# Rotation and gate products on GpSimd, earlier query loads and direct first chunks in an attention and experts layer on eight cores

**Trace summary.** One profiled execution on the slowest core, in us unless ns is written; L12 is line 12 of the kernel. 1 busy time (PEld: TensorE's weight loads), 2 busy tenths in 40 slices (PEclk: granted clock), 3 DMA queues, 4 the chain that ended last, 5 costly groups with the idle time before them and its releaser, 6 DMA issues.

```text
span 3666.0 us, 62638 instructions; the slowest of 8 cores (3625.9 to 3666.0 us)
## 1 busy us (share of the span) xinstructions
PE 2757.1 (75%) x14384; PEld 1296.3 (35%) x14384; DVE 1990.2 (54%) x2511; ACT 1773.8 (48%) x3677; POOL 237.1 (6%) x209
## 2 busy tenths in 40 slices
PE   3466667885888887888888777888887798877764
PEld 1234434332333343343333433433333333333321
DVE  4222246654766655666656546666665576554443
ACT  0122322353555554555555545655555576555543
POOL 0000000044000000000000000000000001001111
PEclk8788889898999998999999989999999999988877
DMA  9555422313222223222222312222222001111223
GB/s 151 115 118 126 99 80 91 99 45 78 53 38 52 57 72 71 47 62 47 39 57 51 76 45 57 61 47 39 57 51 59 24 24 37 53 58 63 77 87 108
DMA packets 105148, 244.65 MB, mean 67 GB/s; under 512 B 16100, under 2 KB 66180, under 8 KB 98052
## 3 DMA queue, kind: packets, MB, share of 16 engines
q0 software_dynamic: 18864, 82.85, 14.4%
q1 hardware_dynamic: 85972, 157.81, 13.4%
HBM read 273.64 MB, written 48.91 MB: 88 GB/s over the span
## 4 chain that ended last, share of the span: by engine, by line
PE 56%; DVE 17%; issue 11%; DMA 6%; ACT 5%; POOL 2%; SPq 1%; DVEq 1%; another core or an unknown queue 0%; ACTq 0%; POOLq 0%
PE AUX L447 12%; PE CTX L582 11%; PE S L563 10%; DVE MX L626 9%; PE AUX L516 8%; PE AUX L521 4%; PE AUX L534 3%; PE AUX L529 3%; ACT P L885 2%; DMA QP<-q_d 2%; PE AUX L540 2%; DVE CXB L686 2%; DMA XT<-xbf_d 1%; POOL XN L1069 1%; DVE XN L757 1%
## 5 line engine op out<-in xcount | busy, mean ns | idle before, releaser
L626 DVE TENSOR_REDUCE MX<-AUX 128x2 f32<-128x1024 f32 (+2 forms) x1200 | 1338.6, 1137 | 573.9 <-PE AUX L447 400.7
L885 ACT ACTIVATE P<-S 128x512 bf16<-128x512 f32 (+9 forms) x2560 | 1256.3, 534 | 654.8 <-PE S L563 380.5
L582 PE MATMUL CTX<-P,VP 128*128 128x512 bf16 (+9 forms) x2560 | 927.0, 364 | 374.1 <-ACT P L885 228.7
L447 PE MATMUL AUX<-KP,QP 128*128 128x512 bf16 (+2 forms) x2400 | 734.6, 381 | 335.1 <-DVE MX L626 128.4
L563 PE MATMUL S<-QP,KP 128*128 128x512 bf16 (+9 forms) x2560 | 928.0, 365 | 4.9 <-ACT P L885 0.7
L582 PEld LDWEIGHTS CTX<-P,VP 128*128 128x128 bf16 x2560 | 255.6, 100 | 747.8 <-issue 575.9
L447 PEld LDWEIGHTS AUX<-KP,QP 128*128 128x128 bf16 x2400 | 189.7, 99 | 723.1 <-issue 685.6
L563 PEld LDWEIGHTS S<-QP,KP 128*128 128x128 bf16 x2560 | 254.2, 99 | 289.2 <-issue 73.6
L849 ACT ACTIVATE EO<-AUX,BKQ 128x512 bf16<-128x512 f32 (+1 forms) x168 | 104.5, 673 | 439.6 <-PE AUX L516 430.0
L671 DVE TENSOR_TENSOR T<-EO,TAB 128x1024 bf16<-128x1024 bf16 x80 | 55.3, 691 | 436.9 <-ACT EO L849 436.6
L516 PE MATMUL AUX<-XT,WK 128*128 128x512 bf16 x768 | 199.7, 420 | 90.2 <-DMA XT<-xbf_d 55.2
(11 more groups left out here) (90 smaller groups left out, 1846.8 us busy)
## 6 DMA issues: line engine op xcount, KB each, us to landing
XT<-xbf_d SPq DMA_DIRECT2D x46, 1024.0 KB, 5.7
FW<-gu POOLq DMA_DIRECT2D x64, 512.0 KB, 5.2
TAB<-tab SPq DMA_DIRECT2D x48, 384.0 KB, 6.6
FW<-dn POOLq DMA_DIRECT2D x32, 512.0 KB, 5.1
XN<-x SPq DMA_DIRECT2D x32, 512.0 KB, 4.1
out<-XN SPq DMA_DIRECT2D x32, 512.0 KB, 2.9
KP<-ST SPq DMA_DIRECT2D x192, 64.0 KB, 2.0
QP<-q_d SPq DMA_DIRECT2D x32, 260.0 KB
```

What stands on the lines that cost most here:

```text
L447: i = e.matmul(aux[:, 512 * hh:512 * hh + cols], qp[:, qbuf(s), h, 128 * qt:128 * (qt + 1)], kp[:, n % NSLOT, h, 0:cols], start=True, stop ...
L582: e.matmul(CTX[:, c0:nq], vp[:, n % NSLOT, kt % 4, VO[h]:VO[h] + 128], P[t % 3][:, c0:nq], start=first, stop=last).then_inc(s_pv, 1)
L626: e.tensor_reduce(mx[:, m, 2 * p:2 * p + 2, qt, c], aux[:, :].rearrange("p (b n) -> p b n", b=2)[:, :, 0:cols], axis=AX.X, op=ALU.max).the ...
L885: e.activation(P[t % 3][:, c0:nq], S2[t % 3][:, c0:nq], AF.Exp, scale=0.125).then_inc(s_exp, 1)
```

**Starting point.**

| | before |
|---|---|
| time, median of 3 runs | 3663.51 us |
| profiled execution: time, span of its slowest core | 3667.69 us, 3666.0 us |
| busy PE, DVE, ACT, POOL | 2757.1, 1990.2, 1773.8, 237.1 us |
| chain that ended last | PE 56%, DVE 17%, issue 11%, DMA 6%, ACT 5% |
| granted TensorE clock, that core | 0.914 of full speed |

**Computes.**

```
Q, K, V = x @ Wq + bq, x @ Wk + bk, x @ Wv + bv
qe, qo = Q[..., ::2], Q[..., 1::2]                 # K alike, over all 1024 columns
Q = concat([qe*cos - qo*sin, qe*sin - qo*cos], -1)
... 16 heads of 64
scores = where(causal, -inf, Q @ K.T)
h = layernorm(x + (softmax(scores / 8) @ V) @ Wo + bo)
... the 2 of 8 experts of a token, for the first 2048 tokens' rows (M = 2048)
gate, up = min(h @ Wg + bg, 7), clip(h @ Wu + bu, -7, 7)
y = sum over experts of weight * ((up + 1) * gate * sigmoid(1.702 * gate) @ Wd + bd)
out = layernorm(h + y)
```

**Patch.** GpSimd takes the rotations from the sixth on, in three instructions instead of four, and the products of the gate; the evacuated halves (EO) have two buffers. Queries are loaded after the superblock before last begins. Chunks 2 and 3 are cast from the input straight to XT, and the copies in memory (`xbf_d`) are made later. K, Q, B and O units are cut in two parts. The side rows are transposed on TensorE (unit T, evacuated by ScalarE) instead of by way of memory. The table of maxima MX is bf16.

```diff
-    PARTS = {"K": 1, "Q": 1, "Q2": 1, "V": 1, "B": 1, "O": 1, "G": 1, "D": 1, "S1": 1, "M": 1}
+    PARTS = {"K": 2, "Q": 2, "Q2": 1, "V": 1, "B": 2, "O": 2, "G": 1, "D": 1, "T": 1, "S1": 1, "M": 1}
...
-                        items.append((share, 8 if x.kind in ("K", "Q", "O", "B") else 4, (x, p, parts)))
+                        items.append((share, 1 if x.kind == "T" else 4, (x, p, parts)))
...
-    EO = sb("EO", [128, 1024], BF16)
+    EOS = [sb(f"EO{i}", [128, 1024], BF16) for i in range(2)]
...
-    MX = sb("MX", [128, 3 * 128], F32)
+    MX = sb("MX", [128, 3 * 128], BF16)
...
+        if x.kind == "T":
+
+            e.wait_ge(s_hb, x.a + 1)
+            for k in range(8):
+                i = e.matmul(aux[:, 128 * k:128 * (k + 1)], H1[:, 1024 * x.a + 128 * k:1024 * x.a + 128 * (k + 1)],
+                             IDENT[:, :], start=True, stop=True)
...
-    def dve_rope(e, x):
+    def rotate(e, x):
...
-        t2 = T[:, 0:2 * nq]
-        e.tensor_tensor(t2, EO[:, 0:2 * nq], tab[:, 0:2 * nq], ALU.mult).then_inc(s_rope, 1)
-        e.wait_ge(s_rope, 4 * r + 1)
-        e.tensor_tensor(st[:, 0:nq], t2[:, 0:nq], t2[:, nq:2 * nq], ALU.subtract).then_inc(s_rope, 1)
-        e.wait_ge(s_rope, 4 * r + 2)
-        e.tensor_tensor(t2, EO[:, 0:2 * nq], tab[:, nq:3 * nq], ALU.mult).then_inc(s_rope, 1)
-        e.wait_ge(s_rope, 4 * r + 3)
-        e.tensor_tensor(st[:, nq:2 * nq], t2[:, 0:nq], t2[:, nq:2 * nq], ALU.subtract).then_inc(s_rope, 1)
+            e.wait_ge(s_rope, 3 * r)
+        even, odd = (EOS[r % 2][:, nq * i:nq * (i + 1)].unsqueeze(1).to_broadcast([128, 2, nq]) for i in range(2))
+        st2, t2 = (a[:, 0:2 * nq].rearrange("p (a c) -> p a c", a=2) for a in (st, T))
+        tab2 = [tab[:, nq * i:nq * (i + 2)].rearrange("p (a c) -> p a c", a=2) for i in range(2)]
+        e.tensor_tensor(st2, even, tab2[0], ALU.mult).then_inc(s_rope, 1)
+        e.tensor_tensor(t2, odd, tab2[1], ALU.mult).then_inc(s_rope, 1)
+        e.wait_ge(s_rope, 3 * r + 2)
+        e.tensor_tensor(st2, st2, t2, ALU.subtract).then_inc(s_rope, 1)
...
-        e.tensor_scalar(U1, U1, -7.0, None, ALU.max).then_inc(s_gu, 1)
-
-    def dve_glu_tail(e, x):
+
+    def pool_glu(e, x):
+        e.wait_ge(s_gu, 2 * x.i + 2)
+        e.tensor_scalar(U1, U1, -7.0, 1.0, ALU.max, ALU.add).then_inc(s_up, 1)
         e.wait_ge(s_sg, 2 * x.i + 2)
         e.tensor_tensor(GL, SG[:, :], G1, ALU.mult).then_inc(s_gl, 1)
...
             for x in rope_at.get(k, ()):
-                dve_rope(e, x)
+                if x.rope < 5:
+                    rotate(e, x)
...
-        xcast(2)
         e.dma_start(WQ[0][:, :], io["wq"][0]).then_inc(s_wq[0], 16)
         e.dma_start(XQ, io["xqT"]).then_inc(s_xq, 16)
-        xcast(3)
+        for n in range(2, 4):
+            e.wait_ge(s_u, od.find[("V", n - 2, 1, 0, 0)].u + 1)
+            e.dma_start(XT[n - 2][:, :], io["x0T"][n]).then_inc(s_xs[n], 16)
         pool_weights(e, 1)
-        xcast(0)
-        xcast(1)
+        for i in range(4):
+            xcast(i)
...
         for k in range(len(od.slots)):
+            for x in rope_at.get(k, ()):
+                if x.rope >= 5:
+                    rotate(e, x)
+            for x in tail_at.get(k, ()):
+                pool_glu(e, x)
...
-                at(od.begin[s - 1] + 1, "q", s)
+                at(od.begin[s - 2] + 1, "q", s)
```

More of the change, by code:

```diff
@@ L169, in build @@
             if m == 0:
-                longs += [(0.25, Unit("O", 3, 0)), (0.3, Unit("O", 3, 1))]
+                longs += [(0.25, Unit("O", 3, 0)), (0.3, Unit("O", 3, 1)), (0.6, Unit("T", 0)), (0.62, Unit("T", 1))]
             else:
@@ L279, in build_program @@
     ctxs_d = dram("ctxs_d", [8, 128, 256], BF16)
-    h1_d = dram("h1_d", [NQ2, D], BF16)
     def sb(name, shape, dt):
@@ L295, in build_program @@
     TAB = [sb(f"TAB{i}", [128, 1536], BF16) for i in range(2)]
-    TABQ = sb("TABQ", [128, 768], BF16)
     P = [sb(f"P{i}", [128, 512], BF16) for i in range(3)]
-    EO = sb("EO", [128, 1024], BF16)
+    EOS = [sb(f"EO{i}", [128, 1024], BF16) for i in range(2)]
     T = sb("T", [128, 1024], BF16)
@@ L328, in build_program @@
     XQ, H1T = HB[:, 0:2048], HB[:, 0:2048]
+    H1 = HB[:, 2048:4096]
+    TABQ = HB[:, 3072:3840]
     BVB, INTT, CXS = HB[:, 2048:3072], HB[:, 2048:4096], HB[:, 2048:4096]
@@ L354, in build_program @@
     s_wo = sem("wo_ld")
-    s_xs = [sem(f"xt_first{i}") for i in range(2)]
+    s_xs = [sem(f"xt_first{i}") for i in range(4)]
     s_xt = [sem(f"xt{i}") for i in range(2)]
@@ L366, in build_program @@
     s_fw = [sem(f"fw{i}") for i in range(4)]
-    s_h1d, s_h1t = sem("h1_st"), sem("h1_t")
+    s_hb, s_h1t = sem("h1_bf"), sem("h1_t")
     s_dnb = [sem(f"dnb{i}") for i in range(2)]
@@ L385, in build_program @@
     s_lse = sem("ln_sum")
-    s_lg = sem("ln_gate")
+    s_lg, s_up = sem("ln_gate"), sem("up_bounded")
     s_xb, s_dt, s_dm = sem("xbias"), sem("down_bias_part"), sem("down_bias")
@@ L413, in pe_bank @@
         elif y.kind == "G":
-            e.wait_ge(s_gu, 3 * y.i + 2)
+            e.wait_ge(s_gu, 2 * y.i + 2)
         elif y.kind == "D":
@@ L420, in pe_bank @@
             e.wait_ge(s_row, y.i + 1)
+        elif y.kind == "T":
+            e.wait_ge(s_h1t, y.i + 1)
         else:
@@ L424, in pe_x @@
     def pe_x(e, n):
-        if n < 2:
+        if n < 4:
             e.wait_ge(s_xs[n], 16)
         else:
-            e.wait_ge(s_xt[n % 2], 16 * (n // 2))
+            e.wait_ge(s_xt[n % 2], 16 * (n // 2 - 1))
     def s1_cols(x):
@@ L489, in pe_waits @@
             e.wait_ge(s_fw[pc % 4], 16 * (pc // 4 + 1))
-            e.wait_ge(s_h1t, 128)
+            e.wait_ge(s_h1t, 2)
         else:
@@ L504, in pe_unit @@
             pe_turn(e, x)
+            return
+        if x.kind == "T":
[3 more added lines that the diff above has]
+                             IDENT[:, :], start=True, stop=True)
+            i.then_inc(s_u, 1)
             return
@@ L618, in build_program @@
     ffn_slot = last_d.slot + LAG
+    side_o = od.find[("O", 3, 1, 0, 0)]
     def dve_max(e, x):
@@ L668, in dve_rope @@
         if r > 0:
-            e.wait_ge(s_rope, 4 * r)
-        t2 = T[:, 0:2 * nq]
-        e.tensor_tensor(t2, EO[:, 0:2 * nq], tab[:, 0:2 * nq], ALU.mult).then_inc(s_rope, 1)
-        e.wait_ge(s_rope, 4 * r + 1)
-        e.tensor_tensor(st[:, 0:nq], t2[:, 0:nq], t2[:, nq:2 * nq], ALU.subtract).then_inc(s_rope, 1)
-        e.wait_ge(s_rope, 4 * r + 2)
-        e.tensor_tensor(t2, EO[:, 0:2 * nq], tab[:, nq:3 * nq], ALU.mult).then_inc(s_rope, 1)
-        e.wait_ge(s_rope, 4 * r + 3)
-        e.tensor_tensor(st[:, nq:2 * nq], t2[:, 0:nq], t2[:, nq:2 * nq], ALU.subtract).then_inc(s_rope, 1)
+            e.wait_ge(s_rope, 3 * r)
[6 more added lines that the diff above has]
+        e.tensor_tensor(st2, st2, t2, ALU.subtract).then_inc(s_rope, 1)
     def dve_copy(e, t):
@@ L711, in dve_glu @@
         e.tensor_scalar(U1, aux[:, 512:768], BGU[:, col + 8:col + 9], 7.0, ALU.add, ALU.min).then_inc(s_gu, 1)
-        e.wait_ge(s_gu, 3 * x.i + 2)
-        e.tensor_scalar(U1, U1, -7.0, None, ALU.max).then_inc(s_gu, 1)
-    def dve_glu_tail(e, x):
+    def pool_glu(e, x):
+        e.wait_ge(s_gu, 2 * x.i + 2)
+        e.tensor_scalar(U1, U1, -7.0, 1.0, ALU.max, ALU.add).then_inc(s_up, 1)
         e.wait_ge(s_sg, 2 * x.i + 2)
@@ L721, in dve_glu_tail @@
             e.wait_ge(s_u, od.find[("D", x.a - 1, 3, 0, 0)].u + 1)
-        e.scalar_tensor_tensor(INTT[:, 256 * x.b:256 * (x.b + 1)], U1, 1.0, GL,
-                               ALU.add, ALU.mult).then_inc(s_int, 1)
+        e.wait_ge(s_up, x.i + 1)
+        e.tensor_tensor(INTT[:, 256 * x.b:256 * (x.b + 1)], U1, GL, ALU.mult).then_inc(s_int, 1)
     def dve_down(e, x):
@@ L799, in vector_program @@
                 dve_copy(e, copy_at[k])
-            for x in tail_at.get(k, ()):
-                dve_glu_tail(e, x)
             for x in norm_at.get(k, ()):
@@ L817, in vector_program @@
             for x in rope_at.get(k, ()):
-                dve_rope(e, x)
+                if x.rope < 5:
+                    rotate(e, x)
             for x in scale_at.get(k, ()):
                 dve_scale(e, x)
+            if k == side_o.slot + 5:
+                e.wait_ge(s_u, side_o.u + 1)
+                for u in range(2):
+                    e.wait_ge(s_on, u + 1)
+                    e.tensor_copy(H1[:, 1024 * u:1024 * (u + 1)],
+                                  ACC[:, 1024 * u:1024 * (u + 1)]).then_inc(s_hb, 1)
             if k == ffn_slot:
@@ L845, in act_unit @@
             e.wait_ge(s_u, x.u + 1)
-            if x.rope > 0:
-                e.wait_ge(s_rope, 4 * x.rope - 1)
+            if x.rope > 1:
+                e.wait_ge(s_rope, 3 * x.rope - 4)
             for half in range(2):
-                e.activation(EO[:, nq * half:nq * (half + 1)], aux[:, 512 * half:512 * half + nq], AF.Identity,
+                e.activation(EOS[x.rope % 2][:, nq * half:nq * (half + 1)], aux[:, 512 * half:512 * half + nq], AF.Identity,
```

(37 more changed lines are left out.)

**After the run.** New time over old: 0.9584, so faster.

The changed kernel takes 3508.1 us (median of 4 runs, 3504.6 to 3521.2) against 3663.5 us; the ratio is 0.9584, with a 95% interval of 0.9551 to 0.9617. That is 155 us or 4.2% less, against 135 forecast. Runs in which a die showed a lower granted clock are left out of the times, but for the longest with the rotations on VectorE (3538.9 us), in whose trace only the other die, cores 4 to 7, is read.

What follows compares the result with a forecast made beforehand. The prediction took TensorE's fixed-order work, busy for 75% of the span, as the bound, so only its waits could shrink: 3663 - 110 - 35 - 30 - 10 + 15 + 35 = 3528 us, between 3430 and 3640.

Steps and rivals of the forecast that it cites:

- its largest term: TensorE's waits for VectorE's head copies and maxima: 110 of 267 us go because VectorE loses the rotation.
- a term with the wrong sign: Rotations overlapping VectorE, and bank holding by units in two parts: counted as a loss, +35 us.
- its premise: TensorE is busy for 75% of the span in a fixed order, so a gain must come out of its waits.
- Rotation leaves VectorE: VectorE loses 181 us of work and a 436.9 us stand that queues maxima and head copies: -110 us.
- Units in two parts: Bank holding by units in two parts, counted together with rotations overlapping VectorE: +35 us.
- Queries two ahead: Loading queries two superblocks ahead touches only TensorE's query waits after the first 700 us, 48 us: -35 us taken.
- First chunks cast directly: At the start, direct casts of chunks 2 and 3 remove the 55.2 us transfer out and back; later casts move back: -30 us.
- Side rows: Transposing on TensorE, without the round trip by memory: -10 us.
- GpSimd's longer rotation: Rotation takes about 7 us instead of 2.2; off the path in the main part, but delays three side queries: +15 us.
- The feared other side: GpSimd slows VectorE beside it; a tenth of 1990 us enters TensorE's path: 3728 us; over 2% slower, chance 0.08.

**Why the prediction was right, and where it was right for the wrong reason.**

The forecast was 3528 us; 3508 were measured, from 3663.5. That the sum came so near is luck: its largest term was not borne out, a term with the wrong sign made up for it, and its premise, that a gain must come out of TensorE's waits, holds for less than half of the gain.

**The main cause.** The largest single part is that K, Q, B and O units are cut in two: with whole units alone put back the kernel took 3572.9 us, 65 of the 155 us. Next come the queries loaded two superblocks ahead: with one superblock alone 3549.8 us, so 42. What the change's name speaks of, rotations and gate products on GpSimd, is worth 24: with both on VectorE it took 3531.8 us, and the two intervals (ratios of 0.9623 to 0.9691 and 0.9551 to 0.9617) only just miss each other. These costs of undoing overlap and don't add up to a list of shares. The bf16 table of maxima was not tested by itself.

**A gain must come out of the waits: less than half did.** The forecast held TensorE's own work, 75% of the span, for fixed. Means over the cores, TensorE was idle for 913 us before and 844 in the changed kernel, but its busy time fell too, from 2737 to 2651 us, with the same matrix products. (The trace models the ends of matmuls, so busy time is compared here, not taken for the time of pure work.) By the clock's records, its matmuls ran for 391 us at the lower of two levels, 1.2 GHz instead of 2.4, before, and for 275 us in the changed kernel. At half speed that costs 195 and 137 us, so 58 of the 86 us are the clock; the other 28 are not attributed. TensorE's work was broken into 1460 stretches before and 1334 after.

**Rotation leaves VectorE: -110 forecast, about 7 measured.** In superblocks 6 to 26, the longest stretch with projections (1884 us before, 1785 in the changed kernel), it is worth 32 us, which the slower rotations on GpSimd mostly lose again elsewhere. This is the step that failed. It took the 436.9 us that VectorE stood idle ahead of a rotation for time in which maxima and head copies queued while TensorE waited for them. With the rotations back on VectorE the kernel took 3515.5 us; with VectorE coming to 46 of the 84 four slots later, 77 us of the standing wait vanished and the time was 3518.6. ScalarE's waits in the kernel before tell what the idle time was:

```profile
ACT EO L849 <- PE AUX L516: 430.0, 80, 39.6
```

VectorE waited for ScalarE, which waited for TensorE, which was still computing the unit. Laid over each other in the trace of the kernel before (means over the cores), VectorE's stand of 446 us and TensorE's waits for head copies share 0.7 us, and its waits for maxima next to nothing. Nor did work queued behind the stand delay TensorE: when the 46 rotations came later, the stand fell from 200 to 125 us and TensorE's waits for anything of VectorE stayed at 334 and 333. What the stand does not cost, the rotation's work does: with the rotations back on VectorE (cores 4 to 7), TensorE's waits for maxima and head copies rose by 42 us, well under the 110, while its waits for exponentials fell by 21 and those for queries by 19, which gave most of it back.

**Units in two parts: counted within +35, measured -65.** The forecast saw only that a unit holds its buffer longer. It does: with halves and early queries alone added to the kernel before, TensorE's waits for maxima and head copies rose from 267 to 325 us. What it missed is that whole units cost TensorE busy time. Between the kernel with whole units and the changed one (means over the cores) the span differs by 68 us; busy time makes 58 of them (2710 against 2651) and all waits together only 10 (853 against 844). Matmuls at 1.2 GHz ran for 333 us with whole units and 275 with halves, which costs 29 of the 58; the other 29 are not attributed, and TensorE's work is broken into 1451 stretches with whole units and 1334 with halves.

The waits mostly changed places. With halves TensorE waited 55 us less for exponentials and 16 less for maxima, but 17 more for head copies and 26 more for an evacuated buffer. By stages, superblocks 6 to 26 gained 50 us (busy time 30, waits for exponentials 30, maxima 11, against 21 more for evacuations), 0 to 3 gained 18, all of it busy time, and 27 to 35 nothing, where 26 us less for exponentials were replaced by 24 more for head copies. Why fewer stops should go with the higher clock level was not tested.

**The two need each other.** In superblocks 6 to 26, from 1884 us, halves and early queries alone give 21, which is what the queries are worth there in the changed kernel (20). The whole change but for the halves gives 48 (1835), and everything together 99. Halves alone and queries alone were not added to the kernel before, so how the 21 divide is an inference. The waits show why: halving moves TensorE's wait from ScalarE to VectorE, and only a VectorE with less to do keeps it from growing there. Means over the cores, TensorE's waits in us at all lines (EO: for the evacuation of a buffer), and its busy time with the part at 1.2 GHz:

```
                         for P   maxima  head copies  EO     busy    at 1.2 GHz
before                   231.7   171.3   138.3        14.1   2736.7  390.6
changed                  196.6   140.5   135.7        37.9   2651.2  274.5
whole units              251.5   156.7   118.4        12.3   2709.6  333.3
nothing on GpSimd        174.9   184.1   150.4        37.8   2668.6  309.4
halves + queries alone   172.6   197.0   165.8        39.8   2683.5  343.0
```

**Queries two ahead: -35 forecast, 42 measured.** Read from the wait's rows past 700 us (48 us), and right.

**First chunks cast directly: -30 forecast, 1 measured.** The wait for the chunks went (55.2 to 2.0 us), but a wait of 70.4 us for the first queries took its place. The chain in the changed kernel from 60 to 150 us (start, length) runs through their rotation and store:

```profile
58.04 16.50 DMA TAB<-tab
74.77 0.69 DVE ST L684
75.46 0.61 DVE T L685
76.30 39.48 another core or an unknown queue
118.88 0.61 SPq L1132
119.52 23.34 DMA q_d<-ST
143.03 3.63 DMA QP<-q_d
```

The long piece without a name is VectorE, which may not rotate the first queries until an earlier store of keys has landed and its buffer ST is free:

```profile
DVE ST L684 <- DMA KP<-ST: 39.1, 1, 39.1
```

So two stores stood in the stream of casts, that of keys for 39 us and that of the queries for 23 (32 KB each). With the second weights and three casts held until these queries had landed, VectorE's wait was gone, the queries' store took 2.3 us and the first exponential came 58 us earlier. At the end 23 us of that were left: other transfers were in the way, but TensorE then waited 42.5 us for chunks whose copies had been held, with the DMA engines 91% busy in the first of these waits.

**Side rows: -10 forecast, 27 measured in the changed kernel, about 35 in reach.** In superblocks 4 and 5, where the side rows pass to the experts, the kernel before took 375.5 us, the changed one 348.6, halves and early queries alone 374.5, and the changed kernel with nothing on GpSimd 339.6. Between the last two lies the wait for the experts' first weights, 33.4 us, which stood behind 16 scalings and additions in GpSimd's order (5 us each pair). In the kernel before, a wait for queries (19.7 us) stood before that one and covered a part of it, so that the weights' own wait was 10.7 us. In the changed kernel the weights are issued first, but the additions now stand ahead of the first gate product on GpSimd: TensorE waited 17.2 us once, at 835 us, for an exponential behind it. The transposition on TensorE and the spacing of the additions were not parted.

**GpSimd's longer rotation: +15 forecast, 12 measured, and 9 more that it didn't count.** A rotation takes 6.4 us there. In the side superblocks, where queries are needed at once, the kernel with rotations on VectorE was 12 us faster, and in superblocks 4 and 5 it was 9 us faster.

**The feared other side,** GpSimd slowing VectorE by a tenth, came for one instruction: the head's product of two operands from SBUF went from 685 to 753 ns on average, 10 us in all, and with nothing moved to GpSimd it took 692. The 1200 maxima, which read PSUM, went from 1137 to 1142 ns. The Trainium skill, SBUF — State Buffer, section "SBUF: two separate sides", says that the two engines share a port pair that one of them holds for a whole instruction, against VectorE's instructions with two SBUF inputs among others; the trace agrees with both numbers.

**What to carry to other kernels.**

An engine's idle time costs only if something that TensorE needs next is behind it: follow the releaser of the releaser, and if the chain of waits comes back to the engine that sets the pace, the time is free; laying the two engines' idle times over each other settles it. A long unit between short steps makes the engine that evacuates it in order stand; halve it, but check that the engine which serves the longer-held buffer has room, since the wait otherwise only changes its name. Compare the busy time of the engine that sets the pace too, with its granted clock, and not only its waits: here the work was the same and its time was not. When a transfer is taken out of a start that is full of transfers, look for the next one in need of the same engines, and issue what isn't needed yet behind it.

**What the runs showed of the hardware that was not expected.**

The rotation's product of 128x1024 bf16 takes 2119 ns on GpSimd and 690 on VectorE, 3.1 times as long, while an f32 addition of the same shape takes 2359 ns on GpSimd: as far as a product and an addition compare, the narrower type helps it by a tenth. The Trainium skill, GPSIMD Engine Reference, section "Elementwise — side-by-side cycle accounting", gives about twice VectorE's time for an f32 addition; no run here has that addition of two SBUF operands on VectorE, and for bf16 the ratio measured here is larger.

VectorE's head product took 696 ns on average before, 769 in the changed kernel and 679 with nothing moved to GpSimd (means over the cores). The longest one says nothing here: on some core it reached 2.8 us in all three.

With the same matrix products, TensorE's matmuls ran at 1.2 GHz for 333 us with whole units and for 275 with halves; the runs show this difference, not its cause.

A store of the first rotated queries, 32 KB, that took 23 us to land among the casts took 2.3 us with them held back.
